# A new order for the tail of the prologue, with two LayerNorm batches moved among x1's first column blocks

### What is the reference?

```python
mod = (_silu(L0_c) @ L0_wmod).reshape(8, 6, 1, -1)
sa, ca, ga, sb, cb, gb = (mod[:, i] for i in range(6))
# ga, gb: sign kept, size at least 0.25
h = _layernorm(x) * (1 + ca) + sa
# _L0_attn_ref(h): weights are 4-bit codes times a scale for each block of 64, plus LoRA of rank 16
attn = (q(h) + k(h) + v(h)) / 3.0
x1 = h + o(attn)
d = down(silu(gate(x1)) * up(x1))
x = x + ga * (x1 + d)
h = _layernorm(x) * (1 + cb) + sb
x = x + gb * _L0_ffn_ref(h)          # silu(h Wg) * (h Wu), times Wd
```

### Which lines change?

The first load of attention codes is split in two, and unit 0's first clip and first square with it. The LoRA high half goes from ScalarE to VectorE. Statistics of batches 2 and 3 (`ln_first(1)`) move behind `attn_low(3)`, the modulation of batch 1 from VectorE to ScalarE behind the last square, `clip_a(3, 2)` forward. On TensorE `fold(2)` goes ahead of `prep_sums(3)`, and the transposes of batches 2 and 3 go behind column blocks (0, 0) and (0, 1). Batch 3 is modulated by VectorE, not ScalarE, and the statistics of batches 4 to 7 and the preparation of MLP tile 0 are ordered anew among the blocks.

```diff
-            load_codes_a(0)
+            sp.dma_start(codesA[:, 0, 0:2 * H], codes_a[0, :, 0:2 * H]).then_inc(codes_head, 16)
+            sp.dma_start(codesA[:, 0, 2 * H:NU], codes_a[0, :, 2 * H:NU]).then_inc(codesA_in[0], 16)
...
@@ GpSimd
+            ln_low(1, 1, hT)
             ln_power(1, 4)
             ln_normalise(1, 0)
             ln_normalise(1, 1)
-            ln_low(1, 1, hT)
             ln_low(2, 2, hT)
             ln_power(2, 4)
+            ln_normalise(2, 0)
             ln_low(3, 3, hT)
-            ln_normalise(2, 0)
             ln_normalise(2, 1)
+            ln_low(4, 4, hT)
             ln_power(3, 4)
             ln_normalise(3, 0)
-            ln_low(4, 4, hT)
...
@@ ScalarE
-                if i == 0:
-                    act.wait_ge(lora_in, 16)
-                    act.activation(lora_hi, lora_raw, ACT.Copy, scale=LS).then_inc(lora_split, 1)
...
-                    if i == 3 and u == 3:
-                        ln_high(1, 1)
-                    if i == (4 if u == 3 else 6):
+                    if i == (5 if u == 3 else 6):
                         attn_high(u - 1)
-            ln_modulate(2, 2)
+            ln_modulate(1, 1)
             attn_high(3)
...
-            ln_modulate(3, 3)
...
             x1_high(0, 0)
+            ln_modulate(2, 2)
+            x1_high(0, 1)
             square_m(0, 0)
-            x1_high(0, 1)
+            ln_high(3, 3)
+            x1_high(0, 2)
             square_m(0, 1)
-            x1_high(0, 2)
+            x1_high(0, 3)
             square_m(0, 2)
-            x1_high(0, 3)
             square_m(0, 3)
-            square_m(0, 4)
...
@@ VectorE
+            dve.wait_ge(lora_in, 16)
+            dve.tensor_scalar(lora_hi, lora_raw, LS, None, ALU.mult).then_inc(lora_split, 1)
...
             clip_a(3, 1)
-            ln_first(1)
+            clip_a(3, 2)
             attn_low(1)
+            mod_gates()
             product_a(2, 2)
-            mod_gates()
-            clip_a(3, 2)
-            ln_modulate(1, 1)
             product_a(3, 0)
             attn_low(2)
             product_a(3, 1)
             product_a(3, 2)
             attn_low(3)
-            ln_stats(2, 0)
-            ln_stats(2, 1)
+            ln_first(1)
...
-            ln_moments(2)
             clip_m(0, 0, codesZ)
             x1_low(0, 0)
+            ln_first(2)
             x1_low(0, 1)
+            ln_modulate(3, 3)
             x1_low(0, 2)
+            x1_low(0, 3)
+            x1_low(1, 0)
+            product_m(0, 0, 0)
             ln_first(3)
-            x1_low(0, 3)
-            product_m(0, 0, 0)
-            x1_low(1, 0)
             ln_modulate(5, 5)
...
@@ TensorE
             prep_lora(3)
-            ln_transpose(2, xin[:, 2])
+            fold(2)
             prep_sums(3)
-            fold(2)
             fold_last()
-            ln_transpose(3, xin[:, 3])
...
-                    b = {(1, 0): 4, (1, 1): 5, (1, 3): 6, (2, 0): 7}.get((tg, k))
+                    b = {(0, 0): 2, (0, 1): 3, (1, 0): 4, (1, 1): 5, (1, 3): 6, (2, 0): 7}.get((tg, k))
```

More of the change, by code:

```diff
@@ L173, in ln_bank @@
                 return bank[4:6]
-            if isinstance(L, int) and 4 <= L < NB:
+            if isinstance(L, int) and (L == 2 or 4 <= L < NB):
                 return bank[2:4]
@@ L188, in adaln_kernel @@
         wmod_in = [sem(f"wmod_in{n}") for n in range(6)]
-        codesA_in = [sem("codesA_in0"), sem("codesA_in1")]
+        codesA_in, codes_head, clip_head = [sem("codesA_in0"), sem("codesA_in1")], sem("codes_head"), sem("clip_head")
         tail_used, sq_half, half_used = map(sem, ["tail_used", "sq_half", "half_used"])
@@ L538, in square, with square_first @@
                 act.activation(dst, dst, ACT.Square, bias=bias, scale=scale).then_inc(sq_ready, 1)
+            def square_first():
+                f, scale, bias, _again = SQUARES[0]
+                dst = sq_a(f, 0)
+                act.wait_ge(clip_head, 1)
+                act.activation(dst[:, 0:2 * H], dst[:, 0:2 * H], ACT.Square, bias=bias, scale=scale)
+                act.wait_ge(clip_done, 1)
+                act.activation(dst[:, 2 * H:NU], dst[:, 2 * H:NU], ACT.Square, bias=bias, scale=scale)\
+                    .then_inc(sq_ready, 1)
             def square_a(u, i):
+                if (u, i) == (0, 0):
+                    return square_first()
                 square(u, i, sq_a(SQUARES[i][0], u))
@@ L627, in _ @@
             x1_high(1, 1)
-            square_m(0, 5)
+            square_m(0, 4)
             ln_high(5, 5)
             x1_high(1, 2)
-            square_m(0, 6)
+            square_m(0, 5)
             x1_high(1, 3)
@@ L634, in _ @@
             x1_high(2, 0)
+            square_m(0, 6)
             x1_high(2, 1)
@@ L638, in _ @@
             x1_high(2, 3)
+            x1_high(3, 0)
             weights_high(0, 0)
-            x1_high(3, 0)
             square_m(1, 0)
@@ L720, in clip_a @@
             def clip_a(u, f):
+                if (u, f) == (0, 0):
+                    dve.wait_ge(codes_head, 16)
+                    dve.tensor_scalar(sq_a(f, u)[:, 0:2 * H], codesA[:, 0, 0:2 * H], LIMITS[f][0], LIMITS[f][1],
+                                      ALU.max, ALU.min).then_inc(clip_head, 1)
+                    dve.wait_ge(codesA_in[0], 16)
+                    dve.tensor_scalar(sq_a(f, u)[:, 2 * H:NU], codesA[:, 0, 2 * H:NU], LIMITS[f][0], LIMITS[f][1],
+                                      ALU.max, ALU.min).then_inc(clip_done, 1)
+                    return
                 wait(dve, sq_used, NF * u + f - 3)
@@ L850, in ln_modulate @@
                 wait(dve, ln_lo, L - 1)
+                if L == 3:
+                    dve.wait_ge(ln_mod, 3)
                 for k in range(KT):
@@ L937, in x1_low @@
                                          x1T[:, 4 * tg:4 * tg + 4, 0, k], ALU.mult, ALU.subtract).then_inc(x1_lo, 1)
-            ln_moments(2)
             clip_m(0, 0, codesZ)
             x1_low(0, 0)
+            ln_first(2)
             x1_low(0, 1)
+            ln_modulate(3, 3)
             x1_low(0, 2)
+            x1_low(0, 3)
+            x1_low(1, 0)
+            product_m(0, 0, 0)
             ln_first(3)
-            x1_low(0, 3)
-            product_m(0, 0, 0)
-            x1_low(1, 0)
             ln_modulate(5, 5)
             x1_low(1, 1)
+            x1_low(1, 2)
+            x1_low(1, 3)
             product_m(0, 0, 1)
[L951 to L954, removed]
             x1_low(2, 0)
@@ L957, in _ @@
             x1_low(2, 1)
+            product_m(0, 0, 2)
+            add_lora(0, 0)
             x1_low(2, 2)
@@ L1161, in ln_transpose @@
                 pe.wait_ge(ln_xn, 2 * L + 2)
-                wait(pe, ln_mod, 0 if isinstance(L, int) and 3 <= L <= 4 else L)
+                wait(pe, ln_mod, {2: 0, 3: 0, 4: 3}.get(L, L) if isinstance(L, int) else L)
                 for k in range(KT):
@@ L1210, in _ @@
                     if i == 2:
-                        pe.wait_ge(ln_mod, 3)
+                        pe.wait_ge(ln_mod, 2)
                     for h in range(KT):
```

### What did one profiled run look like?

One profiled execution on the slowest core, in us unless ns is written; L12 is line 12 of the kernel. 1 busy time (PEld: TensorE's weight loads), 2 busy tenths in 40 slices (PEclk: granted clock), 3 DMA queues, 4 the chain that ended last, 5 costly groups with the idle time before them and its releaser, 6 DMA issues.

```text
span 865.8 us, 12100 instructions
## 1 busy us (share of the span) xinstructions
PE 841.6 (97%) x3938; PEld 392.4 (45%) x3938; DVE 460.4 (53%) x582; ACT 384.0 (44%) x455; POOL 238.6 (28%) x175
## 2 busy tenths in 40 slices
PE   4899999999999999999999999999999999999998
PEld 4434544444444444444444444444444444444443
DVE  5997756877777575577777158762121122122112
ACT  8977855777777000477777201123203302311320
POOL 2474713222222000222222224433303302311320
PEclk9999999999999999999999999999999999999999
DMA  9983022244432632122220526760120001001001
GB/s 311 353 219 109 1 73 56 78 97 109 97 101 79 157 105 85 38 73 73 73 73 11 209 56 142 146 154 0 26 89 7 1 36 36 0 12 61 0 0 48
DMA packets 57020, 73.54 MB, mean 85 GB/s; under 512 B 38144, under 2 KB 40064, under 8 KB 55328
## 3 DMA queue, kind: packets, MB, share of 16 engines
q1 hardware_dynamic: 56992, 73.18, 30.4%
HBM read 59.81 MB, written 4.96 MB: 75 GB/s over the span
## 4 chain that ended last, share of the span: by engine, by line
PE 91%; DMA 3%; DVE 3%; SPq 1%; ACT 1%; issue 1%; POOL 0%; POOLq 0%; DVEq 0%; ACTq 0%
PE bank L1311 22%; PE bank L1106 18%; PE bank L1107 18%; PE bank L1105 18%; PE lora_bank L1327 10%; DMA lora_split<-hidden_region 1%; DMA hidden_region<-in_wmod 1%; PE bank L1099 1%; PE lora_bank L1175 1%; DMA z_region<-in_codes_a 1%; DVE x_region L718 1%; DMA weights_region<-gates 0%; PE bank L1166 0%; SPq L263 0%; DVE scratch_region L852 0%
## 5 line engine op out<-in xcount | busy, mean ns | idle before, releaser
L465 POOL TENSOR_TENSOR hidden_region<-scratch_region,hidden_region 128x512 f32 x112 | 147.1, 1314 | 502.0 <-ACT hidden_region L582 502.0
L969 DVE SCALAR_TENSOR_TENSOR scratch_region<-bank,scratch_region 128x512 f32<-128x512 f32 x112 | 77.3, 690 | 234.8 <-PE bank L1311 146.1
L1311 PE MATMUL bank<-x_region,dequant_region 128*128 (+1 forms) x896 | 194.0, 379 | 0.0
L538 ACT ACTIVATE dequant_region<-dequant_region 128x1536 f32<-128x1536 f32 (+1 forms) x118 | 177.5, 1544 | 5.3 <-DVE dequant_region L724 3.2
L1105 PE MATMUL bank<-x_region,weights_region 128*128 128x512 f16 x448 | 169.8, 379 | 0.0
L1106 PE MATMUL bank<-x_region,weights_region 128*128 128x512 f16 x448 | 169.8, 379 | 0.0
L1107 PE MATMUL bank<-x_region,weights_region 128*128 128x512 f16 x448 | 169.8, 379 | 0.0
L582 ACT ACTIVATE hidden_region<-scratch_region 128x512 f32 (+1 forms) x112 | 70.4, 629 | 195.8 <-DVE scratch_region L969 195.8
L1311 PEld LDWEIGHTS bank<-x_region,dequant_region 128*128 x896 | 87.6, 98 | 105.8 <-issue 0.3
L1327 PE MATMUL lora_bank<-down_weights_region,hidden_region 128*128 128x512 f16 x448 | 97.5, 379 | 1.0 <-DVE weights_region L1061 1.0
L1105 PE MATMUL bank<-down_weights_region,hidden_region 128*128 128x512 f16 x224 | 84.9, 379 | 0.0
(11 more groups left out here) (132 smaller groups left out, 765.1 us busy)
## 6 DMA issues: line engine op xcount, KB each, us to landing
dequant_region<-in_scales_m SPq DMA_DIRECT2D x28, 384.0 KB, 5.4
z_region<-in_codes_m SPq DMA_DIRECT2D x9, 768.0 KB, 6.7
z_region<-in_codes_a SPq DMA_DIRECT2D x4, 1024.0 KB, 11.4
z_region<-in_x SPq DMA_DIRECT2D x8, 512.0 KB, 3.9
weights_region<-in_x SPq DMA_DIRECT2D x16, 256.0 KB, 2.6
dequant_region<-gates SPq DMA_DIRECT2D x16, 256.0 KB, 6.4
weights_region<-gates SPq DMA_DIRECT2D x16, 256.0 KB, 3.9
out<-weights_region SPq DMA_DIRECT2D x16, 256.0 KB, 2.0
```

Source lines behind the costliest of these rows:

```text
L465: pool.tensor_tensor(dst[:, 1], hidden_row[:, s], dst[:, 0], ALU.subtract).then_inc(hid_lo, 1)
L538: act.activation(dst, dst, ACT.Square, bias=bias, scale=scale).then_inc(sq_ready, 1)
L969: dve.scalar_tensor_tensor(hidden_row[:, s], up_bank[s], scale, hidden_row[:, s], ALU.mult, ALU.mult)\
L1311: last = pe.matmul(bk.rearrange("p (t n) -> p t n", t=4), F_gu[:, 2 * i + s, g, k * P:(k + 1) * P], h2T[:, bass.ds(4 * tg, 4), a, k], star ...
```

### What were the times without the change?

| | before |
|---|---|
| runs, us | 867.99, 870.30, 870.44; median 870.3 |
| profiled execution, us | 867.9 (its span 865.8) |
| PE busy over the span | 841.6 us, 97% |
| chain that ended last, by engine | PE 91%, DMA 3%, DVE 3% |
| stretch 45 to 71 us, busy | PE 22.21 of 26.00, DVE 24.65, ACT 21.45, POOL 20.15 |
| stretch 71 to 81 us, busy | PE 10.00 of 10.00, DVE 7.04, ACT 5.12 |
| stretch 81 to 110 us, busy | PE 29.00 of 29.00, DVE 23.36, ACT 24.35, POOL 21.10 |
| share of the DMA engines, 30 to 45 us | 1.00 |
| ACT's high half of one LayerNorm batch (L571) | 1.06 us |

### What was predicted before the run?

TensorE was taken to bound the kernel from about 71 us, VectorE to set the pace before. 3.4 + 0.5 - 0.9 - 1.9 - 0.7 = 0.4 us won; predicted 869.3 us, within 865.8 to 872.0.

### What happened to the run time?

New time over old: 1.0023, so close to no change.

| | before | changed |
|---|---|---|
| median, us (20 runs each) | 869.88 | 870.72 |
| range, us | 866.93 to 870.82 | 869.54 to 873.43 |
| ratio, changed to before | | 1.0023, 95% interval 1.0014 to 1.0032 |
| profiled execution, us (span) | 867.9 (865.8) | 870.9 (869.0) |
| first wide modulation product on PE (`mod_wide(2)`) starts, us | 35.41 | 36.61 |

The change made the kernel slightly slower, by 0.8 us in the medians.

What follows compares the result with a forecast made beforehand.

Steps and rivals of the forecast that it cites:

- the one that gave time back: Among x1's blocks, waits for token groups 1 and 2 give back 1.9 and 0.7 us of the lead.
- the one that won time: Ahead of x1, 3.4 + 0.5 - 0.9 us: the first blocks run about 3.0 us early.
- What the first microseconds win: At the start, split load and LoRA half count as nothing: DMA engines are full until 45 us.
- the last of the four units' products comes 3.4 us earlier: Between 45 and 71 us VectorE loses 3.1 us statistics and 1.9 us modulation; ScalarE's squares limit the gain to 3.4.
- Putting `fold(2)`: In TensorE's wait, it saves 2.6 us of matmuls; statistics take back 2.1, net 0.5 won.
- the statistics stand in the way of M1's low halves: On VectorE, 3.1 us of statistics ahead of M1's low halves take back 2.1 us of fold(2)'s saving.
- The wait for token group 1: Among x1's blocks, a 12.2 us chain against TensorE's 10.3 us of work makes TensorE wait 1.9 us.
- that of group 2: Among x1's blocks, the same chain for batch 5 costs token group 2 about 0.7 us more.
- its 875.3 us: Whole-kernel time if one GpSimd low half slowed to 7.6 us stands in front of group 1.
- The strongest way to slower: GpSimd's low half ahead of group 1 takes 7.6 us beside busy VectorE, 5.4 more than elsewhere; slower overall 0.14.

Runs made afterwards that it cites:

- the opening of the change: Kernel before plus only the first codes load, clip and square in two pieces and LoRA high half on VectorE: 869.20 us against 868.29, ratio 1.0009.

### Why was the prediction wrong?

The forecast was 869.3 us, no measurable change with 0.4 us won; measured were 870.72 against 869.88 (ratio 1.0023, 1.0014 to 1.0032), and 2.1 to 2.3 us more than before among executions whose granted clock over the span was 0.999 or 1.0 ("full clock"). Of its two halves, the one that gave time back had the right mechanism, and the one that won time was too large. That the measured time lies within the stated range of 865.8 to 872.0 is no merit of the sum, which had the wrong sign.

The main cause: the change starts x1 3.5 us earlier, counted from TensorE's first wide modulation product (`mod_wide(2)`), and gives back more inside x1's own blocks and at the opening. As a ledger on TensorE, for the profile of the changed kernel shown above and for a second one of the same kernel:

| term | us, first | us, second | where it is read |
|---|---|---|---|
| first wide product to x1's first block | -3.5 | -3.5 | 80.80 - 35.41 = 45.39 before, 78.53 - 36.61 = 41.92 after |
| opening: first wide product later | +1.2 | +0.4 | 36.61 and 35.84 against 35.41 before |
| two sets of transposes now among x1's blocks | +1.7 | +1.7 | 2 x 0.87 us in the timeline |
| waits among x1's blocks | +3.5 | +3.5 | from start to start 2.64 + 0.53 + 0.47 us, less 0.1 before |
| sum | +2.9 | +2.1 | spans 869.0 and 868.0 against 865.8: +3.2 and +2.2 |

The opening differs from one execution to the next. Alone, on the kernel before, it cost 0.9 us at full clock (868.90 against 867.97); taken out of the changed kernel it gave back 0.5 us.

Point by point:

- What the first microseconds win, with the first load of codes split in two, was counted as nothing. It cost time. The LoRA halves are stored at 12.5 us either way, but with the load split, the loads that wait for these stores went out at 23.3 to 24.0 us in five profiles, against 22.5 to 22.7 in the three with one load. TensorE's first wide product hangs on this chain: the load that it waits for is issued behind them. The Trainium skill's page "DMA: Bandwidth & Descriptors" (section Bandwidth) advises loads of 1 MiB and more, from transfers that GpSimd issued; the split made two of half that, issued by SyncE. The runs agree in direction, but do not show that size is the reason.
- That the last of the four units' products comes 3.4 us earlier was right for VectorE: its last row of the four units ended at 69.9 instead of 72.7 us, 4.0 earlier counted from the first wide product. It didn't reach the end, because TensorE had become the limit: in the changed kernel it is busy without a gap from 36.6 to 73.4 us, and its last sums ended only 1.3 us earlier (73.4 against 74.7).
- Putting `fold(2)`, TensorE's folding of unit 2 into M1, into the wait ahead of its last sums was to save 2.6 us; less 2.1 us for the statistics behind it, 0.5 us won. This is the step that failed. The wait was 2.08 us long before, and most of it was already taken away by the other moves, the earlier product among them, which the sum had counted once already. With `fold(2)` back behind the last sums, a wait of only 0.8 us stood there and x1 started 40.9 us after the first wide product instead of 41.9. In front, it holds up the sums and with them the statistics of batches 2 and 3 behind them. It cost 1.0 us at this point (0.8 us in the time, from only three executions at full clock). The earlier product (4.0) and the set of transposes moved out from ahead of x1 (0.9) alone would start x1 4.9 us earlier; it came 3.5 earlier, so `fold(2)` and the statistics lost 1.4 us instead of winning 0.5, the largest miss of the sum.
- That the statistics stand in the way of M1's low halves was right: TensorE waits 1.49 us for M1's low half. With `fold(2)` behind the sums the wait was 0.21 us. VectorE stands idle for 3.25 us just ahead of the last unit's low half (its row at 73.17 us), and the 3.1 us of statistics stand behind it; no run tried them in that gap.
- The wait for token group 1 was forecast at 1.9 us and measured 2.48 (2.64 from start to start), that of group 2 at 0.7 and 0.36 (0.53). A wait of 0.31 us (0.47) for the transposes of batch 7 was not forecast. The mechanism, the statistics of batches 4 and 5 ahead of batch 3 on VectorE, was shown: with batch 3 moved ahead, the 2.48 us wait went, 0.3 us took its place and the kernel took 868.9 us, 1.4 less than the changed one. The excess over 1.9 us is about the 0.8 us for which one small VectorE instruction stood beside GpSimd's low half of batch 2 (0.98 against 0.17 us).
- The 869.3 us is 1.0 below the median of 870.3 known then, of which the sum accounts for 0.4; the prediction doesn't say where the rest comes from, and its 875.3 us starts from 870.3.

With all three parts undone (one load, `fold(2)` behind, batch 3 ahead of the statistics) the kernel took 867.31 us, 0.2% less than before (ratio 0.9980, 0.9971 to 0.9989). The ledger from the first wide product on then gives -4.1 + 1.7 + 1.7 = -0.7 us; measured at full clock were -0.9. So these parts carry the loss; a few tenths of a microsecond of each are not settled.

The strongest way to slower that was named, GpSimd's low half slowed to 7.6 us, did not happen ahead of group 1: it took 2.12 us there. It did happen in the prologue, where it took 8.71 us at 47.9 us beside VectorE's products of two tensors and its clips, and harmed nothing: GpSimd's next low half began 12.78 us after it. The Trainium skill's "GPSIMD Engine Reference" (section Specifications) says that GpSimd shares its SBUF interfaces with VectorE and contends with VectorE instructions that have two SBUF inputs or run in a 2-port performance mode; both of these rows agree with that as far as the products go. The clips have one input, and no run shows in which mode they ran.

### What carries over to other kernels?

When work is taken off an engine that sets the pace, ask at once which engine is full next, from where: a filler that used to fit into a wait becomes a delay once the wait is gone. Work that is pushed behind a new starting point has a new deadline there: add up the in-order chain to that deadline, as for group 1, and put what is due first in front. And the earlier first piece of a load can be paid for by what queues behind it, as the loads of the LoRA halves did here.

### What did the runs show of the hardware that was not expected?

GpSimd's low half and VectorE's clips and products of two tensors did not run side by side. These are VectorE's rows before, during the low half of 7.57 us that began at 46.71 (statistics follow at 52.19):

```profile
45.45 1.75 DVE L742 SCALAR_TENSOR_TENSOR x_region<-dequant_region,constants_region 128x1536 f32<-128x1536 f32 x1
47.12 0.68 DVE L749 SCALAR_TENSOR_TENSOR x_region<-dequant_region,down_weights_region 128x512 f32<-128x512 f32 x1
47.72 1.22 DVE L724 TENSOR_SCALAR dequant_region<-z_region 128x2048 f32<-128x2048 int32 x1
48.85 2.28 DVE L718 SCALAR_TENSOR_TENSOR x_region<-down_weights_region,x_region 128x2048 f32<-128x2048 f32 x1
51.06 1.22 DVE L724 TENSOR_SCALAR dequant_region<-z_region 128x2048 f32<-128x2048 int32 x1
```

They fill 52.19 - 46.71 = 5.48 us, and the low half took 7.57 - 2.13 = 5.44 us more than elsewhere; during the statistics it lost nothing. In the changed kernel such rows fill 6.61 us of the 8.71, which is 6.59 more than 2.12. The other way round, VectorE's 128x4 instruction that began during a low half ended with it and took 0.98 us instead of 0.17.

In some executions TensorE lost its full clock for a while, and in both profiles of such executions the drop stands behind the longest wait, of 2.48 and of 2.09 us; that the wait causes it is argued, not shown. The windows of the changed kernel with one load (length, busy of PE, PEld, DVE, ACT, POOL, granted clock, DMA share, GB/s), around its 2.48 us wait that ends at 91.72 us:

```profile
85.00:90.00 5.00, 4.24 (x20) 1.74 (x18) 3.39 (x8) 2.11 (x4) 3.85 (x5) 1.00 0.69 262
90.00:95.00 5.00, 3.28 (x11) 1.36 (x12) 1.36 (x2) 4.54 (x4) 3.16 (x3) 0.80 0.00 0
95.00:100.00 5.00, 5.00 (x27) 3.25 (x26) 3.53 (x5) 3.49 (x6) 0.00 (x0) 0.86 0.00 0
100.00:105.00 5.00, 5.00 (x33) 2.73 (x32) 4.74 (x14) 2.71 (x4) 4.54 (x4) 1.00 0.01 3
```

The granted clock is below 1 in the window in which the wait ends and in the next one, so part of these ten microseconds ran at the 1.2 GHz level; with the dense blocks that follow it is back at the 2.4 GHz level. The other profile, of the kernel before with the opening of the change, has 0.76 and 0.90 in the two windows from 70 to 80 us, around its wait of 2.09 us that ends at 72.65. The changed kernel's own profile had the same wait of 2.48 us and a granted clock of 1.00 throughout, so the wait does not always bring the drop. Over all runs with a clock on record, executions with a clock of 0.997 or 0.998 were 17 of 55 before (longest wait after 45 us: 2.1 us) and 4 of 12 with the opening added to it (2.1 us); 13 of 29 in the changed kernel, 4 of 12 with one load and 9 of 12 with `fold(2)` behind (2.48 us each); and 0 of 24 in the two kernels without the 2.48 us wait, whose longest was 1.5 or 1.0 us. Such an execution took about 2.0 us more in the changed kernel (872.27 against 870.27) and 2.5 before (870.43 against 867.97).
